# Attention ticks and expert tiles written out, with a deeper ring of expert output tiles

## The edit

Every hardware loop goes: the attention ticks and the expert tiles of both layers are written out, so counters, addresses by tile number and semaphore targets become constants. `yt` and `row_dest` of the experts get four buffers (HELD is 4), and the signal by which GpSimd passed on that a scatter had landed is replaced by a wait of VectorE on the scatter's own semaphore. In layer 1 ScalarE makes `xtT` after both activations of a pair. VectorE's order within a pair becomes: stage both W1 tiles, route both tiles, then for each tile read the next tile's row ends (and in layer 0 its turned rows), read y, stage W2.

```diff
-def run_ticks(eng, tick, ch=None, per=0):
-    for i in range(-LEAD, FIRST):
-        tick(peeled(i))
-    times = (B - FIRST - LEAD) // UNROLL
-    with eng.Fori(0, times) as k:
-        for i in range(FIRST, FIRST + UNROLL):
-            tick(lambda off, n=2: (k * UNROLL + (i + off), k * (UNROLL // n) + (i + off) // n, (i + off) % n))
-    for i in range(FIRST + UNROLL * times, B + LAG):
-        tick(peeled(i))
+def run_ticks(tick):
+    for i in range(-LEAD, B + LAG):
+        tick(lambda off, n=2: (i + off, (i + off) // n, (i + off) % n) if 0 <= i + off < B else None)
...
-        row_dest = [sb(f"row_dest{u}", [P, NT], I32) for u in range(2)]
+        row_dest = [sb(f"row_dest{v}", [P, NT], I32) for v in range(HELD)]
-        yt = [sb(f"yt{u}", [P, NT, D]) for u in range(2)]
+        yt = [sb(f"yt{v}", [P, NT, D]) for v in range(HELD)]
...
+    def scattered_before(eng, s):
+        if s >= HELD:
+            eng.wait_ge(yt_out[s % HELD], yt_out.of(s // HELD - 1))
...  GpSimd
-            def scatter_done(s, k, u):
-                pool.wait_ge(yt_out[u], yt_out.of(k))
-                pool.sem_inc(scattered.handle, 1)
-            with pool.Fori(0, pairs) as k:
+            for k in range(pairs):
                 for n in range(2):
                     scatter(*tile(k, n))
-                for n in range(2):
-                    scatter_done(*tile(k, n))
...  VectorE: route and read_y
-                    dve.wait_ge(scattered.handle, scattered.after(s - 2))
+                    scattered_before(dve, s)
...  VectorE: the order in a pair
-            def ahead(k, n, e):
-                read_end(*tile(k, n))
-                read_xT(*tile(k, n))
-                stage_w2(*tile(k, n), e)
+            def ends(k, n):
+                read_end(*tile(k, n))
+                if l == 0:
+                    read_xT(*tile(k, n))
             def pair(k, more):
                 if more:
-                    e = [stage_w1(*tile(k, 2))]
-                route(*tile(k, 0))
-                if more:
-                    e.append(stage_w1(*tile(k, 3)))
-                route(*tile(k, 1))
-                read_y(*tile(k, 0))
-                if more:
-                    ahead(k, 2, e[0])
-                read_y(*tile(k, 1))
-                if more:
-                    ahead(k, 3, e[1])
+                    e = [stage_w1(*tile(k, n)) for n in (2, 3)]
+                for n in range(2):
+                    route(*tile(k, n))
+                for n in range(2):
+                    if more:
+                        ends(k, n + 2)
+                    read_y(*tile(k, n))
+                    if more:
+                        stage_w2(*tile(k, n + 2), e[n])
...  ScalarE, layer 1
+            def read_xT(s, k, u):
+                act.wait_ge(xt_T.handle, xt_T.after(s))
+                act.activation(xtT[u][:, :], (M0, M1)[u][:, 0:TOK], ACT.Identity, scale=ln_cols[:, 2:3])\
+                    .then_inc(xtT_ready.handle, 1)
-            with act.Fori(0, pairs) as k:
+            for k in range(pairs):
                 for n in range(2):
                     activate(*tile(k, n))
+                if l and k < pairs - 1:
+                    for n in range(2):
+                        read_xT(*tile(k, n + 2))
```

More of the change, by code:

```diff
@@ L47 @@
 EPS_IN = 1e-6
-DVE_MARKS = (96, 134)
 MIDST = (2, 4, 5, 7, 8, 10, 11, 13, 14)
@@ L382, in build @@
                 experts(nc, layer, locals())
-LEAD, LAG, UNROLL, FIRST = 3, 5, 4, 6
-def run_ticks(eng, tick, ch=None, per=0):
-    def peeled(i):
-        return lambda off, n=2: (i + off, (i + off) // n, (i + off) % n) if 0 <= i + off < B else None
-    for i in range(-LEAD, FIRST):
-        tick(peeled(i))
-    times = (B - FIRST - LEAD) // UNROLL
-    if ch:
-        ch.before()
-    with eng.Fori(0, times) as k:
-        if ch:
-            ch.loop(k, per)
-        for i in range(FIRST, FIRST + UNROLL):
-            tick(lambda off, n=2: (k * UNROLL + (i + off), k * (UNROLL // n) + (i + off) // n, (i + off) % n))
[L405 to L408, removed]
-    for i in range(FIRST + UNROLL * times, B + LAG):
-        tick(peeled(i))
+LEAD, LAG = 3, 5
+def run_ticks(tick):
+    for i in range(-LEAD, B + LAG):
+        tick(lambda off, n=2: (i + off, (i + off) // n, (i + off) % n) if 0 <= i + off < B else None)
 def held(at, off):
@@ L601, in _ @@
                 sp.dma_start(dst, src).then_inc(weights_in, 16)
-            run_ticks(sp, tick)
+            run_ticks(tick)
             sp.wait_ge(weights_in, 16 * len(weights))
@@ L671, in tick @@
                     add_experts(*at(3))
-            run_ticks(pool, tick, ch, UNROLL * (7 if l else 5))
+            run_ticks(tick)
             for v in range(HELD):
@@ L813, in tick @@
                 step(first_h, 2)
-            run_ticks(act, tick, ch, UNROLL * (5 if l else 3))
+            run_ticks(tick)
         @block.vector
@@ L1107, in tick @@
                 rows(1, rms_norm, -2)
-            run_ticks(dve, tick, ch, DVE_MARKS[l])
+            run_ticks(tick)
         @block.tensor
@@ L1305, in tick @@
                     turn(by_tile(xn[at(2)[2]]), xn_ready, at(2)[0], xn_T)
-            run_ticks(pe, tick)
+            run_ticks(tick)
 def experts(nc, l, g):
@@ L1330, in experts @@
     xt_in = Transfers([sem(f"xt_in{u}") for u in range(2)], 1)
-    yt_out = Transfers([sem(f"yt_out{u}") for u in range(2)], NT, 0)
+    yt_out = Transfers([sem(f"yt_out{v}") for v in range(HELD)], NT, 0)
     extra_in = Transfers([sem(f"extra_in{u}") for u in range(2)], 1)
-    xt_T, xtT_ready, w1_staged, w2_staged, end_read, routed, first, hidden, second, y_done, scattered = signals(
-        "xt_T", "xtT_ready", "w1_staged", "w2_staged", "end_read", "routed", "first_products", "hidden", "second_products", "y_done", "y_scattered")
+    xt_T, xtT_ready, w1_staged, w2_staged, end_read, routed, first, hidden, second, y_done = signals(
+        "xt_T", "xtT_ready", "w1_staged", "w2_staged", "end_read", "routed", "first_products", "hidden", "second_products", "y_done")
     dve_order, pool_order = sem("tiles_dve_order"), sem("tiles_pool_order")
@@ L1373, in _ @@
                 load_tile(*tile(0, n))
-            with sp.Fori(0, pairs - 1) as k:
+            for k in range(pairs - 1):
                 for n in range(2):
@@ L1384, in _ @@
         def _(pool):
-            pool.sem_inc(scattered.handle, 2)
             ch = Chain(pool, pool_order)
@@ L1392, in scatter @@
                 for t in range(NT):
-                    dest = bass.IndirectOffsetOnAxis(ap=row_dest[u][:, t:t + 1], axis=0)
+                    dest = bass.IndirectOffsetOnAxis(ap=row_dest[s % HELD][:, t:t + 1], axis=0)
                     if l:
-                        ins = pool.indirect_dma_start(expert_out[l], dest, yt[u][:, t, :], None,
+                        ins = pool.indirect_dma_start(expert_out[l], dest, yt[s % HELD][:, t, :], None,
                                                       bounds_check=B * S - 1, oob_is_err=False)
                     else:
-                        ins = pool.indirect_dma_start(expert_out[l], dest, yt[u][:, t, :], None)
-                    ins.then_inc(yt_out[u], 16)
-            def scatter_done(s, k, u):
-                pool.wait_ge(yt_out[u], yt_out.of(k))
-                pool.sem_inc(scattered.handle, 1)
-            with pool.Fori(0, pairs) as k:
+                        ins = pool.indirect_dma_start(expert_out[l], dest, yt[s % HELD][:, t, :], None)
+                    ins.then_inc(yt_out[s % HELD], 16)
+            for k in range(pairs):
                 for n in range(2):
                     scatter(*tile(k, n))
-                for n in range(2):
-                    scatter_done(*tile(k, n))
+            for s in range(slots - HELD, slots):
+                pool.wait_ge(yt_out[s % HELD], yt_out.of(s // HELD))
         @block.vector
@@ L1413, in _ @@
             ch = Chain(dve, dve_order)
-            for s in (xtT_ready, w1_staged, w2_staged, end_read, routed, y_done):
+            for s in (w1_staged, w2_staged, end_read, routed, y_done) + (() if l else (xtT_ready,)):
                 dve.sem_inc(s.handle, 2)
@@ L1457, in read_end @@
                 dve.wait_ge(xt_in[u], xt_in.of(k))
+                dve.wait_ge(routed.handle, routed.after(s - 2))
+                ch.settle()
                 dve.tensor_copy(row_end[u][:, :, :], xt[u][:, :, D:W]).then_inc(end_read.handle, 1)
@@ L1461, in read_xT @@
                 dve.wait_ge(xt_T.handle, xt_T.after(s))
[L1462 to L1466, removed]
+                dve.tensor_copy(xtT[u][:, :], (M0, M1)[u][:, 0:TOK]).then_inc(xtT_ready.handle, 1)
             def route(s, k, u):
@@ L1479, in route @@
                     ch.mark(dve.tensor_tensor(w[:, 0, :], w[:, 0, :], w[:, 1, :], ALU.add))
-                    dve.wait_ge(scattered.handle, scattered.after(s - 2))
-                    dve.scalar_tensor_tensor(out=row_dest[u][:, :], in0=is_first[:, 1, :], scalar=float(B * S),
```

(55 more changed lines are left out.)

## The program it belongs to

```python
for l in (0, 1):
    sa, ca, ga, sb, cb, gb = silu(c[l]) @ wmod[l]          # one row per batch item
    h = layernorm(x) * (1 + ca) + sa
    x = x + ga * attention[l](h)                           # 16 heads of 8, softmax over 256 keys
    h = layernorm(x) * (1 + cb) + sb
    x = x + gb * experts[l](h)
# experts[0]: sum over the top 2 of weight * (relu(h @ W1[e]) @ W2[e])
# experts[1]: xn = h * rsqrt(mean(h*h)) * rms_w
#             score * (silu(xn @ W1[e] + b1[e]) @ W2[e] + b2[e]) for the best e
```

## Baseline

| | before |
|---|---|
| median of 3 runs | 2234.33 us |
| the profiled execution's own time | 2232.88 us |
| its span in the profile | 2231.1 us |
| TensorE (PE) busy | 1661.4 us, 74% |
| VectorE (DVE) busy | 1568.6 us, 70% |
| ScalarE (ACT) busy | 987.5 us, 44% |
| GpSimd (POOL) busy | 880.4 us, 39% |
| instructions | 50544 |

### Profiler output for the unedited kernel

How to read it: one execution, slowest core, us unless ns; L and a number is a source line. 1 busy time by engine, 2 the same in 40 slices (tenths; PEclk the granted TensorE clock), 3 DMA queues, 4 the chain that set the end, 5 groups by cost and what they waited for, 6 DMA issues and landing times. The chain is left out here.

```text
span 2231.1 us, 50544 instructions
## 1 busy us (share of the span) xinstructions
PE 1661.4 (74%) x14050; PEld 1157.3 (52%) x14050; DVE 1568.6 (70%) x4981; ACT 987.5 (44%) x1807; POOL 880.4 (39%) x932
## 2 busy tenths in 40 slices
PE   2488887888888845999953777777777777808885
PEld 1255555555555625989851444444444444406664
DVE  4478877878788735666635888888888889625554
ACT  0265655655566521222211555555555555602332
POOL 0223534434354342444433334444444444313433
PEclk7699999999999977999985999899999999959999
DMA  4333333334333313222235454444544544343332
GB/s 137 52 60 71 73 73 71 69 65 75 69 73 76 70 39 79 67 67 69 64 119 102 88 104 102 107 101 99 115 95 95 118 96 108 65 150 92 105 101 63
DMA packets 267387, 191.98 MB, mean 86 GB/s; under 512 B 26095, under 2 KB 257297, under 8 KB 266468
## 3 DMA queue, kind: packets, MB, share of 16 engines
q1 hardware_dynamic: 251880, 155.28, 33.3%
q0 software_dynamic: 15360, 35.03, 5.1%
HBM read 95.21 MB, written 53.18 MB: 67 GB/s over the span
## 5 line engine op out<-in xcount | busy, mean ns | idle before, releaser
L889 DVE TENSOR_REDUCE mx<-A 128x2 f32<-128x512 f32 x1024 | 685.2, 681 | 201.1 <-PE A L1149 179.1
L743 ACT ACTIVATE probs<-B 128x1024 f32<-128x1024 f32 x512 | 523.5, 1023 | 392.2 <-PE B L1169 195.7
L1149 PE MATMUL A<-stack 126*128 126x256 bf16 x2048 | 397.9, 284 | 168.4 <-DVE mx L889 134.2
L1169 PE MATMUL B<-stack 128*128 128x256 bf16 x2048 | 365.7, 281 | 61.1 <-DMA stack<-mrow 60.1
L1149 PEld LDWEIGHTS A<-stack 126*128 126x128 bf16 x2048 | 164.3, 100 | 335.3 <-DVE mx L889 240.3
L1187 PE MATMUL M<-probs,vals 128*32 128x256 f32 x4096 | 296.1, 407 | 27.2 <-DVE On L912 24.0
L1169 PEld LDWEIGHTS B<-stack 128*128 128x128 bf16 x2048 | 199.4, 102 | 122.2 <-DMA stack<-mrow 35.4
L1583 PE MATMUL B<-xtT,w1s 128*128 128x256 f32 x896 | 219.0, 395 | 39.4 <-DVE xtT L1464 32.6
L644 POOL TENSOR_TENSOR h<-xn,back_rows 128x256 f32<-128x256 f32 x64 | 46.3, 724 | 506.1 <-DVE xn L844 506.1
L658 POOL DMA_INDIRECT gathered<-h,slot_in x192 | 187.0, 974 | 101.3 <-DVE slot_in L1035 52.6
L1592 PE MATMUL A<-w2s,hid 128*128 128x128 f32 x1792 | 219.9, 276 | 5.5 <-issue 5.3
(11 more groups left out here) (183 smaller groups left out, 2503.2 us busy)
## 6 DMA issues: line engine op xcount, KB each, us to landing
stack<-parts SPq DMA_DIRECT2D x768, 64.0 KB
xt<-gathered SPq DMA_DIRECT2D x112, 132.0 KB
probs<-gathered SPq DMA_DIRECT2D x40, 256.0 KB, 2.8
w<-in_w SPq DMA_DIRECT2D x4, 2048.0 KB, 9.9
back_rows<-mod_rows SPq DMA_DIRECT2D x64, 128.0 KB, 3.7
x_mid<-X SPq DMA_DIRECT2D x64, 128.0 KB, 1.9
hid<-expert_out SPq DMA_DIRECT2D x64, 128.0 KB
X<-in_x SPq DMA_DIRECT2D x32, 128.0 KB
```

What stands on the lines that cost most here:

```text
L743: act.activation(probs[c % 4][:, :, :, :], Bp[c % 2][:, :, :, :], ACT.Exp, scale=EXP_SCALE[l][c // 4]).then_inc(b_exp.handle, 1)
L889: dve.tensor_reduce(mx[u][:, h, :], A[h % 2][:, :, :], AX.X, ALU.max).then_inc(a_max.handle, 1)
L1149: ins = pe.matmul(A[h % 2][:, t, :], stack[u][0:n, h, 0, t * P:(t + 1) * P], stack[u][0:n, h, 1, :], start=True, stop=True)
L1169: ins = pe.matmul(Bp[c % 2][:, j, t, :], stack[u][:, h, 1, t * P:(t + 1) * P], stack[u][:, h, 0, :], start=True, stop=(l == 1))
```

## A guess before measuring

Loop turns were taken to cost attention, late xtT from VectorE layer 1's experts, and TensorE to limit layer 0's experts. Savings of 29 + 20 + 42 + 3 = 94 us take 2234 to about 2140 us, range 2105 to 2175 us.

## On the chip

Run time went down by 5.1%.

The changed kernel takes 2119.18 us, the median of 4 runs (2117.49 to 2124.9), against 2234.6 us for the kernel before in the same comparison. The ratio is 0.9489, 95% interval 0.9461 to 0.9517: 115 us, or 5.1%, faster. The profiled execution has a span of 2123.1 us.

The account below looks back on a forecast made before the run.

Parts of the forecast that it names:

- three helps in layer 1: Experts, layer 1: ScalarE makes the two copies, VectorE's chain gets shorter, four output buffers take the scatter off it; together 42 us.
- Attention, 49 us forecast: Attention of both layers: writing out the ticks saves 5.9 us per loop turn, 29 us in layer 0, and 20 us in layer 1.
- the 20 us of layer 1: Attention, layer 1: same loop shape as layer 0, counted at 20 us, less because its ticks look more bound by VectorE.
- the jump and the arithmetic on counters: Attention loop: jump back, after which every engine waits for instructions, plus arithmetic on counters, together 5.9 us per turn.
- Experts of layer 1, 42 us forecast: Experts, layer 1: TensorE sets the pace at about 8.2 us per pair instead of 10.29, saving 2.1 us for 20 pairs.
- Experts of layer 0, 3 us forecast: Experts, layer 0: TensorE busy 55.12 of 56 us, so at most some 4 us to win; 3 us counted.
- The fear of straight code: Expert tiles: straight code might pay a 5.9 us fetch wait 28 times, 165 us more, 2305 us; chance of slower 0.04.

## Looking back

### Why the prediction was right, and where it was wrong

The kernel was forecast at 2140 us and takes 2119 us. Two causes carry most of the 115 us. The attention ticks written out alone take the kernel from 2236.9 to 2182.2 us (55 us). In the experts it is the wait of VectorE for a scatter to land, which four output buffers remove: with two buffers and all the rest of the change the kernel takes 2191.6 us, 72 us more than with four. The 55 and the 72 us are more than 115 us together, because in the experts the rest of the change loses without the buffers: 2191.6 us is 9 us more than with the attention ticks alone written out, and the experts of layer 0 took 399.0 us in that run, against 380.5 us in the kernel before and 364.2 us in the changed one. A third part lies in layer 1 alone: with the four buffers, but with VectorE's order and its copy of xtT as before, the kernel takes 2144.8 us, 25 us more than the whole change. The forecast named the buffers as one of three helps in layer 1 and gave them no part in layer 0.

**Attention, 49 us forecast: right in size.** The forecast compared the spacing of a store that is issued once per tick: 91.5 us for a turn of four ticks in the loop, 85.7 us for four ticks at the head of the pipeline, outside it. It took 5.9 us times five turns, 29 us, for layer 0, and put down 20 us for layer 1. The traces of before and after differ by 27 us and 20 us there. Reading the loop's price from like work inside and outside it was sound, though five turns have only four jumps between them and the average turn took 91.1 us. No row stood behind the 20 us of layer 1, so that figure was in part luck; the kernels with attention written out lie 20 to 30 us below the kernel before in that stage (676.8 to 687.1 for 706.9 us).

The forecast named the jump and the arithmetic on counters as the price and did not split them. With one jump back in place of four, layer 0 took 15.5 us less, at most 5.2 us for each jump, while layer 1 took 1.5 us less. It also said that every engine waits for instructions after a jump. The traces show this of VectorE at every jump. In the attention of layer 0 of the kernel before, the view of its waits has this row, with four waits for four jumps:

```profile
DVE mneg L896 <- issue: 11.8, 4, 3.4
```

"issue" is idle time in which the engine waited for nothing that the profile shows. In layer 1 there are four more such waits (2.8 to 3.2 us), with one jump per layer there is one in each, and in the kernels with attention written out there is none. TensorE mostly stands behind VectorE. Timeline, attention of layer 0, first a jump like three of the four (ticks of 26.6 to 26.8 us), then the one where TensorE was late by itself (a tick of 28.4 us):

```profile
292.24 0.17 DVE L896 TENSOR_SCALAR mneg<-mx 128x16 bf16<-128x16 f32 x1 [2.83 <-issue]
293.39 0.61 PE L1149 MATMUL A<-stack 126*128 126x256 bf16 x2 [2.56 <-DVE mx L889]
```

```profile
385.15 0.17 DVE L896 TENSOR_SCALAR mneg<-mx 128x16 bf16<-128x16 f32 x1 [3.41 <-issue]
385.76 1.03 PE L1149 MATMUL A<-stack 126*128 126x256 bf16 x4 [5.13 <-issue]
```

The windows at these two jumps (busy us of PE, weight loads, DVE, ACT, POOL, then the granted clock) show what follows the idle time:

```profile
290.00:297.00 7.00, 4.44 (x32) 2.26 (x33) 3.02 (x10) 1.88 (x4) 4.30 (x5) 0.61 0.50 95
383.00:390.00 7.00, 4.24 (x30) 2.33 (x30) 2.97 (x9) 1.02 (x1) 3.78 (x4) 0.55 0.47 93
390.00:397.00 7.00, 6.57 (x67) 4.85 (x64) 4.78 (x12) 4.34 (x9) 2.89 (x3) 0.96 0.01 4
```

After 2.6 and 5.1 us without a matmul the granted clock is 0.61 and 0.55 on average over the 7 us, mostly the lower level of 1.2 GHz, where it was 1.00 in the 7 us before; 0.96 follows. How the 5 us of a jump divide between the idle time and the lower clock was not measured.

The Trainium skill, page "Advanced Engine Details and Errata", section "ISA Cache", gives an engine 32 KB for instructions, two lines of 16 KB with 256 instructions each, and 128 KB on TensorE. The trace has packets of the line's size (57 on one queue, 0.93 MB), and three of them moved between 380 and 392 us, where TensorE was late by itself, and none between 470 and 482 us, where only VectorE was. That the idle time is a fetch of code is therefore likely; no view shows what an engine's store held. The Trainium skill, the same page, section "Control Flow Timing", puts a branch at 51 to 108 ns; VectorE's 2.8 us here are far more, so the branch itself is not the price.

**Experts of layer 1, 42 us forecast, 45 us measured: size right, mechanism only in part.** The forecast said that TensorE, busy for 8.16 us of a pair of 10.29 us, would set the pace at 8.2 us once xtT came in time; the pair takes 8.11 us. But TensorE's busy time for the same matmuls fell as well: it is 47.20 of 50 us now, 7.7 us of a pair. The remaining 0.4 us of each pair it stands ahead of W2, until ScalarE has finished SiLU of the first tile. Timeline, layer 1 experts, kernel after:

```profile
1998.86 2.02 PE L1580 MATMUL A<-w2s,hid 128*128 128x128 f32 x16 [0.40 <-issue]
```

The last of that tile's four activations ends at 1998.76 us. So the pace is set by TensorE and ScalarE in turn, and that the sum of the two comes near the forecast 8.2 us is in part luck.

The forecast listed ScalarE's copy, the shorter work of VectorE and the four buffers side by side and weighed none. The runs weigh them. With two buffers and all the rest of the change, VectorE waits 56.4 us for scatters and a pair takes 9.7 us. With four buffers, everything written out, and VectorE's order and its copy of xtT as before, a pair takes 9.3 us and the kernel 2144.8 us, since xtT still stands behind the reading of y. With four buffers and one of the two, the new order alone (2124.0 us) or ScalarE's copy alone (2121.6 us), the pair is 8.1 us. ScalarE's copy, which the forecast named first, is worth nothing measurable beside the new order.

**Experts of layer 0, 3 us forecast, 16 us measured: the step that failed.** The forecast read 55.12 us busy of 56 us as TensorE at its limit, with some 4 us to win at most, and gave the four buffers nothing to do in this stage. But the pair went from 7.84 to 7.47 us with the same matmuls at the same full clock, 0.37 us times 35 pairs, 13 us, and two long pairs late in the stage (9.8 and 9.25 us) fell away, 3 us. Timeline of PE in the experts of layer 0, kernel before, then kernel after:

```profile
930.79 1.95 PE L1592 MATMUL A<-w2s,hid 128*128 128x128 f32 x16
932.84 3.72 PE L1583 MATMUL B<-xtT,w1s 128*128 128x256 f32 x16
936.40 0.38 PE L1574 MATMUL M<-ident,xt 128*128 128x128 f32 x2
```

```profile
930.98 1.95 PE L1580 MATMUL A<-w2s,hid 128*128 128x128 f32 x16
932.77 3.62 PE L1571 MATMUL B<-xtT,w1s 128*128 128x256 f32 x16
936.22 0.38 PE L1562 MATMUL M<-ident,xt 128*128 128x128 f32 x2
```

From the start of the last W2 group to the W1 group it was 2.05 us and is 1.79 us; the W1 group to the next transpose was 3.56 us and is 3.45 us. Each matmul is shown until its modelled end, so a small stall at the hand-over can hide inside "busy". The Trainium skill, page "Perfetto Trace Analysis", section "Summary: the profiler window per engine type", says that TensorE's reported end is an estimate; the trace agrees, with 371 matmuls in 55.12 busy us before and 393 in 56.00 after. What held the pair was the wait for the scatter in VectorE's work, behind which the next xtT stands: 25.4 us of such waits in the kernel before. With two buffers and all the rest of the change they are 60.1 us and the pair takes 8.36 us; with four they are gone and the pair takes 7.47 us, with VectorE's order as before too. Writing the expert tiles out without anything else made the kernel slower, 2251.0 for 2236.9 us. Whether four buffers would give the whole 16 us with the loops kept was not run.

**The fear of straight code.** The forecast's way to a slower kernel, fetch waits in expert tiles that run only once, did not come: after the first, the pairs of layer 0 lie at 7.46 to 7.47 us one after the other, and those of layer 1 at 8.09 to 8.11 us, while the instruction queue moved 1.87 MB in place of 0.93 MB.

### What to carry to other kernels

When a ring of buffers is freed by a transfer's landing, look at what the waiting engine holds up behind that wait: here 68 us of waits ahead of a small index tile held up the copy that TensorE needed next, and four buffers in place of two removed them. The other parts did not pay in layer 0 without that: with two buffers, the new order and the written-out tiles, a pair took 8.36 us, against 7.84 us before any of them. Compare like work inside and outside a hardware loop before believing that the loop is free; here a body of four attention ticks paid up to 5.2 us at each jump in layer 0, while writing out the small loops over pairs of tiles won nothing by itself. And count instructions per microsecond as well as the busy share before calling TensorE the limit.

### What was not expected of the hardware

A busy share of 98.4% on TensorE left room for 4.7% less time per pair in the same stage (7.84 to 7.47 us) at an unchanged granted clock of 1.00. Taking the loops out of the expert tiles alone cost 14 us, of which 11.4 us lie in the experts of layer 0, with VectorE's waits for the scatter 27.8 us longer in sum over both layers (40.6 + 55.5 against 25.4 + 42.9 us). And one jump in a body of 8 ticks in place of four gained 15.5 us in layer 0's attention but 1.5 us in layer 1's, where the tick with the jump was 29.9 us long (1489.10 to 1518.99 us) and the other ticks of the loop did not get shorter. Ticks nearly as long stand in layer 1 without any loop: the changed kernel has one of 27.8 us, in which VectorE waits 4.80 us for TensorE, and TensorE 4.66 us for a transfer, with the granted clock at 0.52 from 1493 to 1500 us.
